# Projecting the first attention inside the peak ring, scoring the last groups in paired 64-row products, and reordering loads

## What was changed

The first attention's heads are gathered at step 35 and projected at step 44, each into a bank taken from the three of the scores; ScalarE copies them out and inverts the sums as exp(-ln x), GpSimd refines the inverse, divides, and adds the projection to the residual. The two last groups' scores were made of queries padded with zeros to 128 rows by GpSimd; they are now 64-row products of both halves in turn. The upward products use three pairs of banks, and those of expert 1 are issued in the steps too. The downward products wait for each part of their input and use bank 7. SyncE issues the loads of the second attention's convolved keys and queries behind the maxima of group 1 in place of group 0, and both experts' weights one group later.

```diff
 VW = 32
-UP_AT = (58, 59, 60, 61)
+UP_AT = (55, 56, 57, 58, 59, 60, 61, 62)
+GATHER_AT, PROJECT_AT = 35, 44
+UP_BANKS = ((0, 1), (2, 3), (4, 5))
+DOWN_BANKS = (7, 7, 7, 7, 7, 7, 4)
+LAST_DOWN_BANKS = (5, 7)
 EPS0, EPS1 = 1e-5, 1e-6
...
 TURN_AT = {3: 1, 11: 2, 19: 3, 27: 4, 35: 5, 43: 6, 51: 7}
-BANK_6_UNTIL, BANK_3_FROM = 45, 50
-PADDED_FROM = 6
-PAD_AFTER = {4: 6, 5: 7}
+PAIRED_FROM = 6
 HEAD_SCALE = (1.0 / math.sqrt(HD), 1.0 / 2.828125)
...
-    last, scores, turns = {4: None, 5: None, 6: None, 3: None}, {}, {}
-
-    def take(t):
-        banks = (4, 5, 6) if t < BANK_6_UNTIL else (4, 5) if t < BANK_3_FROM else (4, 5, 3)
-        bank = min(banks, key=lambda b: -1 if last[b] is None else last[b][0])
+    last, scores, turns, outs = {4: None, 5: None, 6: None}, {}, {}, {}
+
+    def take():
+        bank = min(last, key=lambda b: -1 if last[b] is None else last[b][0])
         return bank, last[bank] and last[bank][1:]
 
     at = 0
     for t in range(-1, KT * ALL_G - 1):
         for n in (2 * t + 2, 2 * t + 3):
-            scores[n] = take(t)
+            scores[n] = take()
             last[scores[n][0]], at = (at, "score", n), at + 1
         if t in TURN_AT:
             g = TURN_AT[t]
-            turns[g] = take(t)
+            turns[g] = take()
             last[turns[g][0]], at = (at, "turn", g), at + 1
-    return scores, turns
-
-
-SCORE_BANKS, TURN_BANKS = score_banks()
+        if t in (GATHER_AT, PROJECT_AT):
+            name = "heads" if t == GATHER_AT else "proj"
+            outs[name] = take()
+            last[outs[name][0]], at = (at, name), at + 1
+    return scores, turns, outs
+
+
+SCORE_BANKS, TURN_BANKS, OUT_BANKS = score_banks()
 TURN_BANKS[0] = 6, None
-LAST_IN_6 = max(n for n, (bank, _) in SCORE_BANKS.items() if bank == 6)
 
 
 def offsets(widths):
...
                 v.tensor_tensor(acc, o1_tok, ps[:, 6, OWN:2 * OWN], ALU.add).then_inc(S["acc_ready"], 1)
                 dve.wait_ge(S["acc_ready"], 1)
 
-            beside = {47: (lambda: heads_out(0),), 48: (expert_norm,), 49: (expert_normed,), 50: (keep_out1,), 51: (route_start,),
-                      53: (route_probs, lambda: route_best(3, 4), lambda: route_best(5, 6), route_difference)}
+            beside = {47: (expert_norm,), 48: (expert_normed,), 49: (keep_out1,), 50: (route_start,),
+                      51: (route_probs, lambda: route_best(3, 4), lambda: route_best(5, 6), route_difference)}
 
 
             for n in range(AHEAD):
...
 
             def bank_read(bank, before):
 
-                if before is None and bank == 3:
-                    pe.wait_ge(S["ring_free"], ring.n)
-                elif before is None and bank == 6:
-                    pe.wait_ge(S["bq_kept"], 1)
-                elif before is not None and before[0] == "score":
+                if before is None:
+                    if bank == 6:
+                        pe.wait_ge(S["bq_kept"], 1)
+                elif before[0] == "score":
                     pe.wait_ge(S["probs_done"], before[1] + 1)
-                elif before is not None:
+                elif before[0] == "turn":
                     pe.wait_ge(S["turned_kept"], before[1] + 1)
+                else:
+                    pe.wait_ge(S["out_stages"], 1 if before[0] == "heads" else 3)
 
             def turn_maxima(g):
...
-
-                n = 2 * (KT * g + s) + side
+            def scores_free(g, s, side):
+
                 if s == 0:
                     pe.wait_ge(m_loaded[side][g % 2], 16 * (g // 2 + 1))
-                bank_read(*SCORE_BANKS[n])
+                bank_read(*SCORE_BANKS[2 * (KT * g + s) + side])
+
+            def head_scores(g, s, side, m):
+
+                i = 2 * pair_of(s, side) + m
+                return mm(ps[:, score_bank(2 * (KT * g + s) + side), m * OWN:(m + 1) * OWN],
+                          score_keys(g, GH * (g % GROUPS) + i, s, side), score_queries(g, side)[:, i, :], start=True, stop=True)
+
+            def key_scores(g, s, side):
+
+                scores_free(g, s, side)
                 for m in range(GH // 2):
-                    i = 2 * pair_of(s, side) + m
-                    ins = mm(ps[:, score_bank(n), m * OWN:(m + 1) * OWN], score_keys(g, GH * (g % GROUPS) + i, s, side),
-                             score_queries(g, side)[:, i, :], start=True, stop=True)
+                    ins = head_scores(g, s, side, m)
                 ins.then_inc(S["scores_ready"], 1)
+
+            def paired_scores(g, s):
+
+                for side in range(2):
+                    scores_free(g, s, side)
+                for m in range(GH // 2):
+                    for side in range(2):
+                        ins = head_scores(g, s, side, m)
+                        if m == GH // 2 - 1:
+                            ins.then_inc(S["scores_ready"], 1)
 
             def sums(g, s):
...
             def gather(a):
 
                 pe.wait_ge(S["o_kept"], GROUPS * (a + 1))
-                pe.wait_ge(S["acc_ready" if a else "xb_ready"], 1)
-                if a == 0:
-                    pe.wait_ge(S["probs_done"], LAST_IN_6 + 1)
-                    pe.wait_ge(S["turned_kept"], ALL_G - 1)
+                if a:
+                    pe.wait_ge(S["acc_ready"], 1)
+                    bank = 6
+                else:
+                    bank_read(*OUT_BANKS["heads"])
+                    bank = OUT_BANKS["heads"][0]
                 for m, sel in enumerate(("sel_o", "sel_den")):
                     for g in range(GROUPS):
-                        ins = mm(ps[VW * g:VW * (g + 1), 6, m * OWN:(m + 1) * OWN], cst[:, CST[sel]:CST[sel] + VW],
+                        ins = mm(ps[VW * g:VW * (g + 1), bank, m * OWN:(m + 1) * OWN], cst[:, CST[sel]:CST[sel] + VW],
                                  o_of(GROUPS * a + g), start=True, stop=True)
                 ins.then_inc(S["gathered"], 1)
 
             def project(a, w, ready):
                 pe.wait_ge(S["ctx_ready"], a + 1)
+                bank = 6
+                if a == 0:
+                    bank_read(*OUT_BANKS["proj"])
+                    bank = OUT_BANKS["proj"][0]
                 for j in range(OT):
-                    ins = mm(ps[:, 6, tile(j)], ctx_t[a][:, tile(j)], wcol(w), start=True, stop=True)
+                    ins = mm(ps[:, bank, tile(j)], ctx_t[a][:, tile(j)], wcol(w), start=True, stop=True)
                 ins.then_inc(S[ready], 1)
...
                 ins.then_inc(S["bias_psum"], 1)
 
 
-            steps = ((46, lambda: gather(0)), (50, lambda: project(0, "o", "wo_ready")),
-                     (55, turn_out1), (56, route),
+            steps = ((GATHER_AT, lambda: gather(0)), (PROJECT_AT, lambda: project(0, "o", "wo_ready")),
+                     (52, turn_out1), (54, route),
                      *((UP_AT[n], lambda n=n: up(n // FC, n % FC // 2, (n % 2,))) for n in range(len(UP_AT))))
             beside = {t: [step for at, step in steps if at == t] for t, _ in steps}
 
                     pe.wait_ge(S["o_t_kept"], 1)
                     pe.wait_ge(landed["we1"], 16 * NDMA["we1"])
                     pe.wait_ge(S["ring_free"], ring.n)
-                if e == half == 1:
+                if e == half == 1 and chunks[0] == 0:
+                    pe.wait_ge(S["route_sum"], 1)
+                if e == 2:
                     pe.wait_ge(S["probs_done"], 2 * KT * ALL_G)
-                if e >= 2:
-                    pe.wait_ge(S["up_done"], FC * (e - 2) + 2 * half + 2)
+                if e >= 3:
+                    pe.wait_ge(S["up_done"], FC * (e - 3) + 2 * half + 2)
                 for m in chunks:
                     at = (e * FC + 2 * half + m) * P
-                    ins = mm(ps[:, 2 * (e % 2) + half, m * OWN:(m + 1) * OWN], we1[:, at:at + P], o1_t, start=True, stop=True)
+                    ins = mm(ps[:, UP_BANKS[e % 3][half], m * OWN:(m + 1) * OWN], we1[:, at:at + P], o1_t, start=True, stop=True)
                 if chunks[-1] == 1:
                     ins.then_inc(S["up_ready"], 1)
...
             begun = None
             for t in range(KT * ALL_G):
                 g, s = divmod(t + 1, KT)
-                if g < ALL_G:
+                if g < PAIRED_FROM:
                     key_scores(g, s, 0)
                 if begun is not None:
                     peak_half(*begun, 1).then_inc(S["ring_full"], 1)
                     begun = None
-                whole = len(RING_STEPS[t]) - (g < PADDED_FROM and len(RING_STEPS[t]) > 0)
+                whole = len(RING_STEPS[t]) - (g < PAIRED_FROM and len(RING_STEPS[t]) > 0)
                 for n in RING_STEPS[t][:whole]:
                     peak_scores(n)
                 if t:
                     sums(*divmod(t - 1, KT))
-                if g < ALL_G:
+                if g < PAIRED_FROM:
                     key_scores(g, s, 1)
+                elif g < ALL_G:
+                    paired_scores(g, s)
                 for n in RING_STEPS[t][whole:]:
                     begun = n, peak_start(n)
```

(121 more changed lines are left out.)

## The computation

```python
x = L0_attn_x                                   # (2, 1024, 128)
for layer in (0, 1):
    xn = layernorm(x)
    x = x + attn[layer](xn) + ffn[layer](xn)
# attn[0]: one head of 128, causal, with rope, gates and cumulative products; ffn[0]: gated, ternary weights
def L1_attn(x):                                 # x: (2, 1024, 128)
    xs = conv(x); xs = xs + xs @ pe_w.T
    q, k, v = heads(xs @ qkv_w.T)               # 16 heads of 8, bf16
    return merge(softmax(q @ k.T / sqrt(8)) @ v) @ out_w.T
def L1_ffn(x):
    q, k, v = heads(x @ Wq), heads(x @ Wk), heads(x @ Wv)   # 16 heads of 8
    out1 = layernorm(x + merge(softmax(q @ k.T / sqrt(8)) @ v) @ Wo + bo)
    probs = softmax(out1 @ Wr)                  # 8 experts
    top_g, top_i = top_k(probs, 2); top_g = softmax(top_g)
    for e in range(8):
        h = gelu(out1 * chosen(e) @ We1[e] + be1[e])
        acc = acc + gate(e) * (h @ We2[e] + be2[e])
    return layernorm(out1 + acc)
```

## Baseline

| what | us |
|---|---|
| median of 3 runs | 288.51 (288.39 to 288.81) |
| the profiled execution's own time | 288.82 |
| span of its slowest core, core 2 | 287.0 (granted clock 0.984) |
| span of core 0 | 283.6 (granted clock 0.998) |
| PE, DVE, ACT, POOL busy in core 2 | 266.4, 189.0, 186.0, 65.0 |

### One profiled run, no edit

One profiled execution on the slowest core, in us unless ns is written; L12 is line 12 of the kernel. 1 busy time (PEld: TensorE's weight loads), 2 busy tenths in 40 slices (PEclk: granted clock), 3 DMA queues, 4 the chain that ended last, 5 costly groups with the idle time before them and its releaser, 6 DMA issues.

```text
span 287.0 us, 4806 instructions; the slowest of 8 cores (283.6 to 287.0 us)
## 1 busy us (share of the span) xinstructions
PE 266.4 (93%) x1774; PEld 149.7 (52%) x1774; DVE 189.0 (66%) x352; ACT 186.0 (65%) x361; POOL 65.0 (23%) x99
## 2 busy tenths in 40 slices
PE   7899999998999999799979999499999999989993
PEld 2465554546545555578744443134343334569992
DVE  2958996698822522044699979389999985434215
ACT  2379887575653563732537568379899989974452
POOL 0083042012000600420106897311045111000000
PEclk9999999999999999999999999789999999999998
DMA  6998821000000100006313784705000000000000
GB/s 149 312 321 42 47 76 55 0 0 2 0 0 0 57 0 0 1 2 199 93 42 82 123 105 54 155 2 150 2 4 5 1 5 2 2 0 0 3 0 18
DMA packets 14487, 15.16 MB, mean 53 GB/s; under 512 B 5368, under 2 KB 11520, under 8 KB 14080
## 3 DMA queue, kind: packets, MB, share of 16 engines
q1 hardware_dynamic: 14464, 14.86, 24.6%
HBM read 13.32 MB, written 1.44 MB: 51 GB/s over the span
## 4 chain that ended last, share of the span: by engine, by line
PE 71%; DVE 12%; ACT 9%; DMA 4%; issue 3%; SPq 0%; ACTq 0%; DVEq 0%
PE ps L886 12%; PE ps L1226 7%; PE ps L1213 7%; PE ps L1176 6%; PE ps L876 5%; PE ps L899 5%; PE ps L1349 5%; PE ps L1291 5%; ACT qk L1635 3%; DMA qslot<-m_t 3%; PE ps L1027 3%; PE ps L1005 3%; PE ps L962 2%; PE ps L1101 2%; PE ps L1017 1%
## 5 line engine op out<-in xcount | busy, mean ns | idle before, releaser
L730 DVE TENSOR_REDUCE neg_m<-ps 128x1 f32<-128x1024 f32 x64 | 73.7, 1218 | 8.6 <-PE ps L1176 8.2
L1635 ACT ACTIVATE qk<-ps 128x512 f32<-128x512 f32 (+1 forms) x128 | 69.0, 610 | 10.4 <-PE ps L1213 8.8
L886 PE MATMUL ps<-we,wf 128*128 128x512 f32 x128 | 57.1, 594 | 0.0
L1213 PE MATMUL ps<-qslot,kslot 64*128 64x256 bf16 (+1 forms) x192 | 34.0, 282 | 4.6 <-DMA qslot<-m_t 3.6
L886 PEld LDWEIGHTS ps<-we,wf 128*128 128x128 f32 x128 | 23.5, 190 | 25.3 <-issue 24.9
L1378 ACT ACT_TABLE_LOAD x23 | 29.5, 1283 | 1.1 <-PEq L1989 0.7
L1213 PEld LDWEIGHTS ps<-qslot,kslot 64*128 64x128 bf16 (+1 forms) x192 | 11.7, 97 | 25.2 <-ACT qk L1635 13.6
L1226 PE MATMUL ps<-qk,wf 128*32 128x256 f32 x256 | 21.8, 414 | 0.1
L1673 ACT ACTIVATE qk<-ps,cols 128x256 f32<-128x256 f32 x32 | 12.8, 476 | 13.4 <-PE ps L1291 13.4
L1176 PE MATMUL ps<-kslot,qk 64*128 64x512 bf16 x64 | 18.6, 384 | 0.1
L1176 PE MATMUL ps<-kslot,qslot 64*128 64x512 bf16 x64 | 17.4, 412 | 0.5 <-DVE neg_m L730 0.3
(11 more groups left out here) (242 smaller groups left out, 456.3 us busy)
## 6 DMA issues: line engine op xcount, KB each, us to landing
we<-in_L_ffn_We SPq DMA_DIRECT2D x2, 1024.0 KB, 6.8
wf<-in_wf SPq DMA_DIRECT2D x1, 1280.0 KB, 17.2
rot<-in_rot SPq DMA_DIRECT2D x1, 1024.0 KB, 11.6
wf<-in_wf SPq DMA_DIRECT2D x1, 1024.0 KB, 14.2
w<-in_w SPq DMA_DIRECT2D x1, 960.0 KB, 9.1
kp_dram<-big SPq DMA_DIRECT2D x12, 64.0 KB
kslot<-kp_dram SPq DMA_DIRECT2D x2, 384.0 KB, 6.5
w<-in_w SPq DMA_DIRECT2D x1, 580.0 KB, 19.4
```

The lines of the kernel that those rows point to most:

```text
L730: v.tensor_reduce(neg_m[:, g % 2, at:at + 1], pair, AX.X, ALU.max, negate=True).then_inc(S["ring_free"], 1)
L886: ins = mm(ps[:, bank, :], wf[:, at:at + P], src[:, blk(fc)], start=fc == 0, stop=fc == FC - 1)
L1213: ins = mm(ps[:, score_bank(n), m * OWN:(m + 1) * OWN], score_keys(g, GH * (g % GROUPS) + i, s, side), score_queries(g, side)[:, i, :], st ...
L1635: fn(probs_of(a, step, pair_of(s, side) * 2 * OWN, 2 * OWN), ps[:, score_bank(n), :], ACT.Exp, scale=HEAD_SCALE[a]).then_inc(S["probs_done ...
```

## Measured

The edit cost 1.1% of the run time.

The change made the kernel slower: 291.88 us (291.13 to 292.3, four runs) against 288.64 us (288.39 to 288.81) for the kernel before on the same chip, a ratio of 1.011 (95% interval 1.0087 to 1.0133). The forecast was 281.8 us. In the profiled execution the cores' spans are 285.8 to 290.2 us and their mean granted clocks 0.963 to 0.981; core 0 is the slowest.

The account below looks back on a forecast made before the run. The prediction took late maxima to stall TensorE, ScalarE to pace the ring's end and TensorE to bound the tail. 288.5 - 3.6 - 2.7 - 1.7 + 1.0 = 281.5, plus 0.3: 281.8 us, range 279.8 to 284.2.

Parts of the forecast that it names:

- The load order removes the stall and the clock loss behind it, 6.3 us.: Peak ring: issuing the second attention's load behind group 1's maxima saves nearly all of a 3.6 us stall, plus 2.7 us.
- The 2.7 us for the clock: Stretch behind the stall on the slowest core: about three steps take 2.0 instead of 1.1 us each at granted clock 0.57.
- The tail loses 1.7 us.: Behind the last softmax, bound by TensorE: one expert's upward products move into the ring's end, saving about 1.7 us.
- The work moved into the ring costs 1.0 us.: Gathering and projecting the first attention where VectorE and ScalarE are busy, four more ScalarE operations, a bank bubble: net 1.0 us lost.
- The pairing alone gives little, since ScalarE paces that stretch.: Ring's end: paired 64-row scores make room on TensorE, but ScalarE is busy 16.07 of 16.30 us; little gain, no separate size.
- 0.3 us for a core that might lose clock somewhere: Allowance added to the summed 281.5 us for a core that still loses clock at an unnamed place.
- The way to a slower time that I named: Maxima late for another reason, stall and clock stay, ScalarE work and bank waits cost 3 us: 289.8 us; slower 0.04.

## Afterwards

### Why the prediction was wrong

The main cause of the slowdown is the replacement of the last two groups' padded 128-row score products by paired 64-row products. It costs TensorE its clock in the last attention steps. With padded scores put back, and everything else of the change kept, the kernel took 283.8 us and the granted clock stayed at 1.00; with the paired scores it took 291.9 us, and the clock fell to 0.50 on all eight cores, from about 232 to 253 us on the slowest. That is 8.1 us, more than the 5 us that the rest of the change gains.

- **"The load order removes the stall and the clock loss behind it, 6.3 us."** Right that the order of the loads was the cause, a little high in size. Done alone it took the kernel from 288.6-289.1 to 284.0 us, some 5 us. The stall (2.5 to 3.7 us of idle TensorE) and the low clock behind it went on every core. The 2.7 us for the clock were those of the one slowest core; the other cores had lost less of it. That run moved the experts' weights too, which had been issued 1.5 us behind the late transfer, so how much of the transfer's 6.36 us came from the load ahead and how much from the weights is not shown apart.
- **"The tail loses 1.7 us."** Right: from the last exponential to the end it took 35.2 us before and 33.5 us after.
- **"The work moved into the ring costs 1.0 us."** Too low: about 2 us by the traces, to which the measured time fits. From the first product for the second attention's maxima to the end of the last reduction, the ring took 38.5 us with the load order alone and 40.0 us with gather and projection in it; the steps behind it, to the last exponential, took 16.5 instead of 16.1 us. With 1.7 us from the tail the net is about zero: 283.8 us with all of this, 284.0 us without.
- **"The pairing alone gives little, since ScalarE paces that stretch."** This is the step that failed. I weighed only the time that the pairing takes off TensorE and called it room; what less work does to TensorE's clock was put at nothing, but for 0.3 us for a core that might lose clock somewhere. In place of "little", the pairing cost 8.1 us within the whole change, and 12.7 us (296.7 against 284.0 us) when it was added alone to the kernel with the new load order. Behind the ring nothing but these scores, the value products and a few small ones keeps TensorE going. Paired, four scores take 0.40 us where padded ones take 0.61, and they start only when two banks are free, where each padded half needs one: TensorE was busy for 2.17 of 4 us just when the clock fell to 0.50. At half clock the same four take 0.61 us and a step with expert products 2.0 us, where the kernel before needs about 1.2 at full clock, and ScalarE, which had set the pace, then waits for TensorE.
- **The way to a slower time that I named** was that the stall would stay and bank waits would cost 3 us. The stall went, so that wasn't it: the 291.9 us lie on that side for another reason.

The fall is a cost by itself: two filler products in each of eight steps, whose result nobody reads, held the clock at 1.00 and took the time from 291.9 to 287.4 us. They did not bring it to 283.8. At full clock ScalarE was still busy for only 3.24 to 3.28 of 4 us with the paired scores and the fillers, against 3.79 to 4.00 with the padded ones. How much of the 3.6 us that remain is the pair's wait for two banks, and how much the filler itself, no run tells apart.

The idle time that the pairs leave isn't needed for the fall. With 64-row products one half after the other TensorE was busy at full clock for 6.17 of 7 us, as with padded products in the same places (6.28 of 7 us, and on another core 3.32 of 4 us). Still the clock went to 0.50 behind the 64-row ones and stayed at 1.00 with the padded ones. It stayed at 0.50 through stretches in which TensorE was busy for 6.00 of 6 us, and the kernel took 297.3 us. The Trainium skill ("TensorE: Matmul & The Clock Gate", What's actually happening) says that the clock is set by how busy the PE has been recently. The paired case agrees (2.17 of 4 us busy, then 0.50). The case of one half after the other shows that the profile's busy time is not that measure: at nearly equal busy time (6.17 and 6.28 of 7 us) the rows in use decided it, and the measurement is what counts here.

That halves in turn overlap is also to be seen: four 64-row products took 0.40 us, four 128-row ones 0.61, and at half clock four in turn took 0.61 us where two of one half took 0.60. The Trainium skill (the same page, Part 3: Packing small matmuls — row/col tiling) says that small products placed in different tiles of the array run at the same time, and this trace agrees. The overlap is real, but ScalarE set the pace and the time that it frees stayed empty; the 64-row products without it lost the clock all the same.

### What to carry to other kernels

Zeros that pad a product to 128 rows are not always waste: here, where another engine set the pace, they were what kept TensorE at full clock for the work behind (283.8 against 291.9 us). Before making TensorE's share of a step smaller, read its busy time and the rows that its products use in that stretch, and price the case that the clock halves. When a change has several parts, run its parts alone: here a 5 us gain from the order of the loads stood hidden behind an 8 us loss.

### What I had not expected of the hardware

- A TensorE that is busy without a break (6.00 of 6 us) can stay at 0.50: with 64-row products one half after the other it did so on core 6 from about 235 to 265 us, through the last steps and nearly 5 us into the tail, whose products have 128 rows and are f32.
- 64-row products did not cost the clock in most of the ring, where score and peak products of both halves overlap and TensorE was busy for 3.96 of 4 us at 1.00. No run here separates the overlap from the rest of the ring's work. One core in eight is an exception: core 3 of the changed kernel, and of the one with fillers, fell to 0.50 inside the ring behind a wait of 1.2 us on ScalarE's copy of the gathered heads, and it came back while TensorE was busy without a break. In the changed kernel:

```profile
217.71 0.28 PE L1207 MATMUL ps<-qk,kslot 64*128 64x256 bf16 x1 [1.17 <-ACT stage_t L1681]
```
```profile
220.00:222.00 2.00, 2.00 (x19) 0.77 (x18) 1.84 (x3) 1.82 (x5) 1.75 (x4) 0.50 0.00 0
222.00:224.00 2.00, 2.00 (x24) 0.94 (x22) 1.99 (x2) 2.00 (x5) 1.25 (x5) 0.73 0.00 0
```

- A 6 KB transfer of maxima needed 6.36 us from its issue, between the load of keys and queries issued ahead of it and the experts' weights issued 1.5 us behind it. The last group's transfer, with no other load near, needed 1.92 us.
